# Second layer of a two-layer block: G formed transposed from rounded halves, with moving keys, and the fused value-output product ahead of the norm products

**Profiler page.** How to read it: one execution, slowest core, us unless ns; L and a number is a source line. 1 busy time by engine, 2 the same in 40 slices (tenths; PEclk the granted TensorE clock), 3 DMA queues, 4 the chain that set the end, 5 groups by cost and what they waited for, 6 DMA issues and landing times. The chain is left out here.

```text
span 1949.6 us, 41857 instructions
## 1 busy us (share of the span) xinstructions
PE 1803.8 (93%) x11984; PEld 1335.4 (68%) x11984; DVE 1352.3 (69%) x3306; ACT 987.9 (51%) x1887; POOL 653.8 (34%) x825
## 2 busy tenths in 40 slices
PE   4999999999999999968999679999999999999996
PEld 2566556565566556547899657777777777777775
DVE  6888888888888888748544346666666666666654
ACT  1555555555555555535444345555555555555552
POOL 3222222222222222217666533333333333333311
PEclk9999999999999999979999879999999999999997
DMA  3562111222222222205533300000000000000000
GB/s 99 156 199 61 55 54 55 63 65 65 65 61 61 63 65 65 91 11 185 168 93 90 105 6 12 12 11 11 7 9 11 11 11 11 11 11 11 11 6 12
DMA packets 106336, 105.53 MB, mean 54 GB/s; under 512 B 13576, under 2 KB 76424, under 8 KB 106024
## 3 DMA queue, kind: packets, MB, share of 16 engines
q1 hardware_dynamic: 102184, 96.44, 16.8%
q0 software_dynamic: 4096, 8.40, 1.4%
HBM read 58.58 MB, written 46.14 MB: 54 GB/s over the span
## 5 line engine op out<-in xcount | busy, mean ns | idle before, releaser
L523 ACT ACTIVATE probs<-ps_b 128x512 f32<-128x512 f32 (+1 forms) x704 | 364.1, 561 | 348.0 <-PE ps_b L336 341.2
L639 DVE TENSOR_REDUCE neg_part<-ps_a 128x4 f32<-128x512 f32 x640 | 407.9, 685 | 30.6 <-PE ps_a L315 29.0
L778 POOL TENSOR_SCALAR_AFFINE_SELECT probs<-probs 128x512 f32<-128x512 f32 x256 | 163.8, 640 | 567.0 <-ACT probs L523 567.0
L315 PE MATMUL ps_a<-k_z,q_pk 128*128 128x512 f32 x640 | 314.4, 494 | 10.4 <-DVE neg_part L639 10.4
L336 PE MATMUL ps_b<-q_max,k_z 128*128 128x512 f32 (+3 forms) x1024 | 287.2, 335 | 6.5 <-ACT probs L523 5.8
L336 PEld LDWEIGHTS ps_b<-q_max,k_z 128*128 128x128 f32 x1024 | 182.7, 189 | 72.2 <-ACT probs L523 51.3
L352 PE MATMUL ps_o<-probs,v_pk 128*32 128x512 f32 (+3 forms) x2048 | 191.8, 446 | 0.0
L315 PEld LDWEIGHTS ps_a<-k_z,q_pk 128*128 128x128 f32 x640 | 123.0, 192 | 52.2 <-DVE neg_part L639 34.1
L1513 PE MATMUL ps<-xn,phi_k 128*128 128x130 f32 x1024 | 118.5, 276 | 0.0
L1513 PEld LDWEIGHTS ps<-xn,phi_k 128*128 128x128 f32 x1024 | 116.0, 191 | 0.1
L1397 POOL TENSOR_TENSOR qn_lo<-phi_q,qn_hi 128x512 fp32r<-128x512 f32 x64 | 93.8, 1479 | 62.9 <-ACT qn_hi L1611 61.7
(11 more groups left out here) (287 smaller groups left out, 3993.8 us busy)
## 6 DMA issues: line engine op xcount, KB each, us to landing
k_z<-k_scratch SPq DMA_DIRECT2D x256, 48.0 KB
q_pk<-q_scratch SPq DMA_DIRECT2D x256, 48.0 KB
k_scratch<-kq_hi SPq DMA_DIRECT2D x32, 256.0 KB, 2.9
q_scratch<-kq_hi SPq DMA_DIRECT2D x32, 256.0 KB, 3.4
x_sorted<-zeros SPq DMA_DIRECT2D x12, 512.0 KB, 4.8
x_in<-x_sorted SPq DMA_DIRECT2D x24, 256.0 KB, 2.8
y_sorted<-y_go SPq DMA_DIRECT2D x24, 256.0 KB, 2.4
k_scratch<-kq_lo SPq DMA_DIRECT2D x16, 256.0 KB, 2.9
```

The lines of the kernel that those rows point to most:

```text
L315: pe.matmul(bank, q_pk[:, ga, s * P:(s + 1) * P], k_z[:, ga, :, kb * P:(kb + 1) * P], start=kb > s, stop=True, skip_group_check=True).then ...
L523: act.activation(probs[:, s % 2, h0:h0 + heads, 0:n], ps_b[score_bank(B_BANKS, UNITS, g, u)][:, 0:heads * n].rearrange("p (h c) -> p h c", ...
L639: dve.tensor_reduce(neg_part[:, ga % 2, s, :, kb], ps_a[score_bank(A_BANKS, BLOCKS, ga, k)][:].rearrange("p (h c) -> p h c", h=GH), AX.X, ...
L778: pool.affine_select(out=diag, in_=diag, compare_op=ALU.is_ge, fill=0.0, base=0, pattern=[[0, GH], [-1, P]], channel_multiplier=1).then_in ...
```

**Old kernel.**

- measured time, median of 3: 1950.65 us (1946.62 to 1953.77)
- profiled execution, its own time: 1951.27 us
- its span: 1949.6 us
- TensorE matmul busy: 1803.8 us, 93%
- VectorE busy: 1352.3 us, 69%
- ScalarE busy: 987.9 us, 51%
- GpSimd busy: 653.8 us, 34%
- in 1350 to 1550 us, second layer: TensorE 193.5, VectorE 131.1, ScalarE 109.7, GpSimd 65.6 of 200 us
- granted TensorE clock there: 1.00
- VectorE reciprocal of the norm (L1808): 16 of 3353 ns

**Reference program.**

```
x = layernorm(x);  q, k, v = split(x @ W_qkv)              # 16 heads of 64
phi_q = relu(q @ RF);  phi_k = relu(k @ RF)                # 64 features
kv   = sum_n phi_k[n] v[n]^T                               # per head
out  = (phi_q @ kv) / (phi_q @ sum_n phi_k[n] + 1e-6)
x    = x + concat(out) @ W_out + b_out
# then: 2 shared and 16 routed experts, the best two by router, silu(g) * u
```

**Change tried.** G is now computed transposed. The stationary operand is the normalized x, rounded into `xg_hi` and the rest `xg_lo`; the moving operand is phi_k, rounded into `phi_k` and the rest `phi_kl`, 512 columns at once. The result needs no transpose and is copied straight into `gt_sb`. Feature 127 of x is replaced by a constant one in `xg_hi`, so the last row of the result is the sum of phi_k; the weight rows are taken relative to that feature (`w_vrel`), since a normalized row sums to zero. Eight DMAs turn the sum row into a column `kcol` for GpSimd, which builds `ksum` of it. The low half of phi_k is made by VectorE out of PSUM, and is now the last reader of the phi_k banks. The order of the norm products and the value-output product is swapped. Some buffers now share memory (the weights' staging with `silu` and `h`, `norm` with `attn_t`, `comb_t` with `x3_lo`).

```diff
@@ routing
+            then(dve.tensor_tensor(w_vrel[:], w_t[:, 16:24, :], w_t[:, 16:24, D - 1:D].broadcast_to([P, 8, D]),
+                                   ALU.subtract))
@@ layer1
-        READERS = {"phi_k": ((s_k,), 8, 0, 0), ...
+        READERS = {"phi_k": ((s_kl,), 8, 0, 0), ...
@@ sync
+                if exists(b):
+                    wait_first(sp, mem["own_sp"], s_gtsb, b, 2, 2, 2 * NB)
+                    wait(sp, s_ksum, b, 1, 0, NB)
+                    for j in range(PAIRS):
+                        sp.dma_start(kcol[:, j:j + 1], gt_sb[D - 1:D, j, :].unsqueeze(2)).then_inc(s_kcol, 16)
@@ tensor
-                    wait(pe, s_k, b, 8, 8, 8 * NB)
+                    wait(pe, s_kl, b, 8, 8, 8 * NB)
+                    wait(pe, s_xgl, b, 1, 1, NB)
...
-                        for j in range(i * PER_BANK, min((i + 1) * PER_BANK, PAIRS)):
-                            c = (j - i * PER_BANK) * (D + 2)
-                            for t in range(NT):
-                                last = pe.matmul(ps[:, OUT + i, c:c + D + 2], phi_k[:, t, tile(j)], xn3[:, t, :],
-                                                 start=(t == 0), stop=(t == NT - 1))
+                        cols = slice(i * 512, (i + 1) * 512)
+                        for t in range(NT):
+                            pe.matmul(ps[:, OUT + i, :], xg_hi[:, t, :], phi_k[:, t, cols],
+                                      start=(t == 0), stop=False)
+                            pe.matmul(ps[:, OUT + i, :], xg_lo[:, t, :], phi_k[:, t, cols],
+                                      start=False, stop=False)
+                            last = pe.matmul(ps[:, OUT + i, :], xg_hi[:, t, :], phi_kl[:, t, cols],
+                                             start=False, stop=(t == NT - 1))
                         last.then_inc(s_g, 1)
...
                 expert_tiles(b, (0,))
-                if exists(b):
-                    wait(pe, s_gsb, b, G_BANKS, G_BANKS, G_BANKS * NB)
-                    for i in range(2):
-                        for j in range(4):
-                            last = pe.transpose(ps[:, OUT + i, tile(j)], g_sb[:, 4 * i + j, 0:D], ident[:])
-                        last.then_inc(s_gt, 1)
                 expert_tiles(b, (1, 2))
-                (the norm products: 8 matmuls ksum x phi_q into NORM)
                 (the value-output product: 16 matmuls gt_sb x w_vo into the ring's kvw banks)
+                (the norm products)
                 expert_tiles(b, (3, 4))
@@ scalar
-                    (three copies into g_sb, and after expert_tile 0 two copies into gt_sb)
+                    for i in range(2):
+                        wait(act, s_g, b, G_BANKS, i + 1, G_BANKS * NB)
...
+                        act.copy(gt_sb[:, 4 * i:4 * i + 4, :],
+                                 ps[:, OUT + i, :].rearrange("p (j c) -> p j c", j=4)).then_inc(s_gtsb, 1)
...
                 expert_tile(b, 0)
+                if exists(b + 1):
+                    wait(act, s_xn3, b, 1, 2, NB)
...
+                    act.copy(xg_hi[:, :, 0:D - 1], xn3[:, :, 0:D - 1]).then_inc(s_xgh, 1)
                 expert_tile(b, 1)
@@ vector
+            def key_low(b, n):
+                if exists(b):
+                    cols = slice(n % 2 * 512, (n % 2 + 1) * 512)
+                    wait(dve, s_k, b, 8, n + 1, 8 * NB)
+                    wait(dve, s_g, b, G_BANKS, 0, G_BANKS * NB)
+                    dve.scalar_tensor_tensor(phi_kl[:, n // 2, cols], ps[:, ring_bank("phi_k", n), :], 0.0,
+                                             phi_k[:, n // 2, cols].bitcast(F32), ALU.max, ALU.subtract
+                                             ).then_inc(s_kl, 1)
             def body(b):
+                key_low(b, 0); key_low(b, 1)
                 (x4 = attention + x_res of batch b-1)
+                key_low(b, 2)
                 (layer norm statistics of x4)
+                key_low(b, 3); key_low(b, 4)
                 (xn4, waits for GpSimd's rstd4)
+                key_low(b, 5); key_low(b, 6); key_low(b, 7)
                 (x4_lo, then the rest as before)
@@ gpsimd
-                    pool.tensor_tensor(ksum[:, :, 0:8], g_sb[:, :, D:D + 1].broadcast_to(...), own_head[:], ALU.mult)
+                    wait(pool, s_kcol, b, 16 * PAIRS, 16 * PAIRS, 16 * PAIRS * NB)
+                    pool.tensor_tensor(ksum[:, :, 0:8], kcol[:].unsqueeze(2).broadcast_to(...), own_head[:], ALU.mult)
...
+                    pool.tensor_tensor(xg_lo[:, :, 0:D - 1], xn3[:, :, 0:D - 1], xg_hi[:, :, 0:D - 1].bitcast(F32),
+                                       ALU.subtract).then_inc(s_xgl, 1)
```

More of the change, by code:

```diff
@@ L194, in layer0_attention @@
         s_kz_zero = sem("s_kz_zero")
-        s_half_set = sem("s_half_set")
         s_bn, s_bn2 = sem("s_bn"), sem("s_bn2")
@@ L547, in _ @@
             act.wait_ge(s_w, 16 * 9)
-            act.wait_ge(s_half_set, 1)
             act.activation(rsum[:, 0:1], minus_half[:, 0:1], ACT.Exp).then_inc(s_tab, 1)
@@ L723, in body @@
                                               pad[:, :, :, MAXROW_HI].bitcast(F32), ALU.subtract).then_inc(s_mcut, 1)
-            dve.memset(minus_half[:], -0.5).then_inc(s_half_set, 1)
+            dve.memset(minus_half[:], -0.5).then_inc(mem["own_dve"], 1)
             dve.memset(v_pk[:], 0.0).then_inc(s_set, 1)
@@ L795, in body @@
                                                ALU.pow).then_inc(s_rstd2, 1)
-            pool.wait_ge(s_half_set, 1)
             first_rstd(-2)
@@ L834, in routing @@
         starts = sb("starts", [P, TILES, E0])
+        w_vrel = sb("w_vrel", [P, 8, D])
         slots_f = sb("slots_f", [P, E0])
@@ L844, in routing @@
         s_f = sem("s_f")
-        s_fa, s_fd = sem("s_fa"), sem("s_fd")
+        s_fa, s_fd = sem("s_fa"), mem["own_dve"]
         s_score = mem["own_act"]
@@ L859, in _ @@
                         pair = (bank - 4) * 2 + c
-                        last = pe.matmul(ps[:, bank, 2 * P * c:2 * P * (c + 1)], w_t[:, 16 + pair, :],
+                        if pair == 0:
+                            pe.wait_ge(s_d, 1)
+                        last = pe.matmul(ps[:, bank, 2 * P * c:2 * P * (c + 1)], w_vrel[:, pair, :],
                                          w_out1[:, pair, :], start=True, stop=True)
@@ L1277, in sem @@
             return ctx.enter_context(nc.semaphore(name))
-        stage = sb("stage1", [P, 2, FFN_TILES * P])
-        spread_stage = sb("spread_stage", [P, PAIRS + FFN_TILES - 1, P])
+        silu = sb("silu", [P, 2, SEQ])
+        h = sb("h1", [P, FFN_TILES, SEQ])
+        h_flat = h[:].rearrange("p i n -> p (i n)")
+        stage = h_flat[:, 0:2 * FFN_TILES * P].rearrange("p (a n) -> p a n", a=2)
+        spread_stage = silu[:].rearrange("p a (j n) -> p (a j) n", n=P)
+        spread_e_stage = h_flat[:, 2 * FFN_TILES * P:(3 * FFN_TILES - 1) * P
+                                ].rearrange("p (i n) -> p i n", n=P)
         w_gate = sb("w_gate1", [P, 2, FFN_TILES * P], F32R)
@@ L1300, in layer1 @@
         rstd3, rstd4 = sb("rstd3", [P, NT]), sb("rstd4", [P, NT])
-        xn3 = sb("xn3", [P, NT, D + 2])
+        xn3 = sb("xn3", [P, NT, D])
+        xg_hi, xg_lo = sb("xg_hi", [P, NT, D], F32R), sb("xg_lo", [P, NT, D], F32R)
         x3_hi, x3_lo = sb("x3_hi", [P, SEQ], F32R), sb("x3_lo", [P, SEQ], F32R)
-        phi_k = sb("phi_k", [P, NT, H1 * HD1])
+        phi_k = sb("phi_k", [P, NT, H1 * HD1], F32R)
+        phi_kl = sb("phi_kl", [P, NT, H1 * HD1], F32R)
         phi_q = sb("phi_q", [P, PAIRS, SEQ])
-        g_sb = sb("g_sb", [P, PAIRS, D + 2])
+        kcol = sb("kcol", [P, PAIRS])
         gt_sb = sb("gt_sb", [P, PAIRS, P])
@@ L1312, in layer1 @@
         ksum = sb("ksum", [P, PAIRS, LOG_ROWS])
-        norm = sb("norm", [P, SEQ])
+        norm = attn_t
         inv = sb("inv", [P, SEQ])
@@ L1325, in layer1 @@
         comb = sb("comb", [P, NT, P], F32R)
-        comb_t = sb("comb_t", [P, SEQ], F32R)
-        silu = sb("silu", [P, 2, SEQ])
-        h = sb("h1", [P, FFN_TILES, SEQ])
+        comb_t = x3_lo[:]
         ps = ctx.enter_context(nc.psum_tensor("ps1", [P, 8, 512], F32))
-        G_BANKS, PER_BANK = 3, 3
+        G_BANKS = 2
         OUT, DOWN, NORM, ROUTE = 4, 5, 6, 7
@@ L1339, in layer1 @@
         s_kps, s_k, s_qps, s_q = sem("c_kps"), sem("c_k"), sem("c_qps"), sem("c_q")
-        s_g, s_gsb, s_gt, s_gtsb = sem("c_g"), sem("c_gsb"), sem("c_gt"), sem("c_gtsb")
+        s_g, s_gtsb, s_kcol = sem("c_g"), sem("c_gtsb"), sem("c_kcol")
+        s_kl, s_xgh, s_xgl = sem("c_kl"), sem("c_xgh"), sem("c_xgl")
         s_kv, s_kva = sem("c_kv"), sem("c_kva")
@@ L1354, in layer1 @@
         s_dn, s_xo, s_out = sem("c_dn"), sem("c_xo"), sem("c_out")
-        READERS = {"phi_k": ((s_k,), 8, 0, 0), "phi_q": ((s_q,), 8, 0, 0), "kvw": ((s_kva,), 2, 0, 0),
+        READERS = {"phi_k": ((s_kl,), 8, 0, 0), "phi_q": ((s_q,), 8, 0, 0), "kvw": ((s_kva,), 2, 0, 0),
                    "inv": ((s_qn,), 8, 0, 0), "x3t": ((s_x3l,), 1, 0, -1), "x4t": ((s_x4l,), 1, 0, 1),
```

(89 more changed lines are left out.)

**Estimate beforehand.** TensorE was taken to bound the second layer, almost never idle except at VectorE's reciprocal chain, 49.4 us a batch. Terms -2.7 + 2.2 + 1.9 + 2.0 = +3.4 us, times 16, +54 us, gave 2004 us, range 1972 to 2028.

**Effect.** The edit cost 4.2% of the run time.

The changed kernel takes 2030.51 us (median of 4 runs, 2028.5 to 2039.27) against 1949.16 us before: 1.0421 times as long, 95% interval 1.0398 to 1.0444. It is slower by 81 us, 27 more than the 54 forecast, and 2.5 us above the top of the range. The profiled execution is the fastest of the four, 2028.5 us, so its span shows 77 of the 81 us.

What follows compares the result with a forecast made beforehand.

Steps and rivals of the forecast that it cites:

- What shrinks: TensorE, second layer: G from 7.27 to 5.5 us, 1.8 less, and eight transposes, 0.87 us, gone; together 2.7 us a batch.
- the wait for silu 1: ScalarE's copy xg_hi waits for xn3 ahead of silu 1, so the second comb spread comes about 1.9 us late.
- Banks held for the low halves: VectorE's eight low halves, 0.68 us each, hold the phi_k banks; about 2.2 us of TensorE idle a batch.
- The order: Value-output product ahead of the norm products no longer fills the 5.4 us reciprocal chain; TensorE waits 2.0 us longer a batch.
- The sum for a turn: Second layer, one batch: -2.7 + 2.2 + 1.9 + 2.0 = +3.4 us.
- The column by DMA: The column fetched by DMA has some 8 us until the norm products and should arrive in time.
- The way to a faster kernel: VectorE finds room for low halves, xg_hi delays nothing TensorE wants: -0.7 us a batch, 1939 us; chance of faster 0.09.

**Why the prediction of a slower kernel was right, and its size was not.**

**Main cause.** TensorE, which sets the pace of the second layer, got three new waits in every turn: for VectorE's low halves of phi_k, which hold PSUM banks; for ScalarE's silu 1, which now stands behind the copy xg_hi; and a longer one for the silu behind the reciprocal, since the value-output product no longer fills part of it. With all three taken out of the changed kernel it took 1959.5 us instead of 2030.5, so 71 of the 81 us hang on them, the fall of the clock included. The largest is the order: with the norm products put back ahead of the value-output product alone, the changed kernel took 1987.2 us, 43.4 less; and with that order swapped alone, the kernel before took 1987.8 us, 38 more.

**What shrinks, and the wait for silu 1: held together, not singly.** G went from 7.27 to 5.6 us (forecast 5.5). The forecast let the eight transposes give back 0.87 us and the wait for silu 1 cost 1.9. Together, +1.03 us forecast, they are +1.05 us from the comb transposes to the second comb spread (5.04 before, 6.09 after). Singly both were too large. With only the copy xg_hi moved behind silu 2, that stretch of TensorE's timeline was 4.9 us (1458.93 to 1463.82) against 5.1 before (1487.32 to 1492.44), so the missing transposes gave back about 0.2 us: TensorE only reached the next wait, for ScalarE and VectorE, earlier. The pause for silu 1 is 1.2 us. The two errors offset each other.

**Banks held for the low halves: held.** VectorE was to free the phi_k banks so late that TensorE idles 2.2 us between the first phi_k tile and the transposes of xn4. The timelines give 8.75 us before (1466.90 to 1475.65) and 10.94 after (1554.83 to 1565.77), +2.2. Without these operations on VectorE a turn at full clock is 51.15 us instead of 53.2.

**The order: held.** The value-output product ahead of the norm products was to cost its whole length, 2.0 us a turn. From norm to comb spread the chain through VectorE's reciprocal and ScalarE is 5.4 us whatever TensorE does in it; the pause in it grew from 1.0 to 2.9 us, and with the order put back alone the turn was 51.35 us, 1.9 less. From the second comb spread to the first phi_k tile, the stretch with this pause in it, it is 2.2 us more (23.7 to 25.9), since the matmuls behind a pause take 0.5 us in the chain and not 0.23.

**The sum for a turn: a little small.** Forecast +3.4 us; the pieces measured are +2.2 (banks), -1.7 (G), +1.05 (transposes and silu 1) and +2.2 (order), together +3.8 us, or 53.2 us. Over 15 turns that is 6 us more than forecast.

**The step that failed: the clock was left out.** The forecast priced every matmul as in the kernel before, where the granted clock is 1.00 in the second layer. In the changed kernel it falls once in a full turn to the lower of its two levels (1.2 GHz), for about 3.4 us, and full turns mostly take 54.2 to 54.7 us, not 53.2. Of the 71.6 us more between the first and the last reciprocal, 15 times 3.8, 57 us, are waits by this estimate, and the other 15 us are put down to the clock. That size is in line with two direct readings: in the kernel without the low halves the same work took 53.46 us in a turn at 0.94 and 51.18 at 1.00, and with the order put back the one full turn at 0.97 took 52.86 us against 51.36. A fall that begins inside a pause costs less: the first full turn, whose fall begins in the long pause, took 53.2 us. A term for the clock stood nowhere in the sum or in the range. The profiled execution is 23 us beyond the forecast of 54: about 15 of them are the clock, about 6 the late first reciprocal told below, and about 3 the waits.

What brings the clock down was tried from several sides. Swapping the order alone in the kernel before brought the clock from 1.00 down to between 0.94 and 0.97 as well, so the new G matmuls are not needed for it. Filling the longest pause, 2.9 us, with ten matmuls whose result nobody uses did not bring it back (0.97, 2037.2 us), while putting the order back alone did (1.00 in 13 of 14 turns). Every fall in a full turn of these traces begins in a pause of TensorE or shortly behind one, and the two kernels whose pauses for silu are 1.0 us at most (the one before, and the one with all three waits taken out) stayed at 1.00 in every full turn. But the kernel with the order put back still has the 1.2 us pause, and the one without the low halves has both long pauses and was at 1.00 in 8 of 13 full turns. So that the pauses bring the clock down is likely and not shown, and what decides it stays open. The Trainium skill, TensorE: Matmul & The Clock Gate, section "A second HAM failure mode: psum-queue depth-cycling", tells of a bf16 kernel whose short idles between groups of matmuls make the clock swing between its two levels. The trace agrees in part: the clock reads 0.50 in the windows behind a pause of 1.2 us, but with the order put back the same pause left it at 1.00, and so did pauses of 1.8 and 1.0 us in the kernel with all three waits taken out.

**The column by DMA: right in full turns, wrong in the first.** The eight DMAs that turn the sum row into a column were to be in time. In the turns of the changed kernel TensorE never waits for it. In the first turn there are no experts to run meanwhile, and TensorE idled 5.04 us for ksum, and the norm products behind that idle time took 3.7 us where they took 1.9 before; this is what makes the first reciprocal 5.8 us late, a term that the sum left out. The eight DMAs are issued 0.6 us apart and each lands 2.1 us later. The Trainium skill, DMA: Bandwidth & Descriptors, section "Anatomy of one DMA — SWDGE (gpsimd) path", gives a fixed cost of about 2.0 us for a DMA on GpSimd's path; these go by SyncE's, and the trace has 1.9 to 2.1 us for 512 bytes.

**The way to a faster kernel.** It needed VectorE to find room for the low halves and silu 1 not to be delayed. Neither held. Even with all three waits gone a turn took 49.35 us, as before the change, because TensorE then waited 1.77 us a turn for the column. That kernel stayed 0.6% above the one before: its first reciprocal came 7.8 us late, with a wait of 7.7 us for the column in the first turn.

**What to carry to other kernels.**

Work that runs inside a fixed chain of other engines is free; moved ahead of the start of that chain it costs its whole length (here 1.9 us a turn), and what leaves the front of a wait gives little back (here 0.2 of 0.87 us). Before adding an operation to an engine that is idle a third of the time, lay out who waits for the buffers it will now hold, since 0.68 us eight times cost 2.2 us a turn here. When a forecast adds pauses to an engine that ran at full clock, give its range an upper side for a lower clock: here that was about 15 us beside 57 us of waits. And lay out the first turn by itself, since it lacks the work that hides a transfer in the others: here it lost 5.8 us.

**What the runs showed of the hardware that was not expected.**

- The clock fell in kernels whose TensorE was idle 6 to 12% of a full turn. The stretches at the lower level lasted 3.4 to 6.8 us and began in a pause or within about 2 us behind one, and one turn without the low halves took 53.46 us at 0.94 against 51.18 us at 1.00 for the same work.
- More TensorE work in a pause did not restore the clock: 2.92 us of idle cut to 0.65 us left it at 0.97 in every full turn. The kernel without the low halves, with the same work in every turn, was at 1.00 in 8 of 13 full turns and at 0.94 or 0.97 in the other 5.
- Turning a row of one partition into a column, by eight DMAs of 512 bytes in 4-byte pieces, takes about 7 us from the copy to its use (second gt_sb copy done at 1504.5 us, ksum done at 1511.5 us), of which the eight issues of 0.6 us are the larger part.
